# Big tiles placed first, one aggregation moved, six dummy matmuls taken out

**Profile.** One profiled execution on the slowest core, in us unless ns is written; L12 is line 12 of the kernel. 1 busy time (PEld: TensorE's weight loads), 2 busy tenths in 40 slices (PEclk: granted clock), 3 DMA queues, 4 the chain that ended last, 5 costly groups with the idle time before them and its releaser, 6 DMA issues.

```text
span 59.6 us, 1338 instructions; the slowest of 8 cores (59.1 to 59.6 us)
## 1 busy us (share of the span) xinstructions
PE 53.1 (89%) x497; PEld 43.7 (73%) x497; DVE 31.6 (53%) x92; ACT 27.2 (46%) x66; POOL 34.2 (57%) x40
## 2 busy tenths in 40 slices
PE   2999998999999992929999999998999999999930
PEld 0435874558478862319999999978999999999920
DVE  1996366799950877642203999997403112060620
ACT  0822268501367990045990817354090826355000
POOL 3964500419999950310599999979999981000000
PEclk9999999999999999999999999999999999999999
DMA  0661179999980008996997500000000000000011
GB/s 0 171 149 25 14 198 371 146 245 294 308 251 3 0 11 212 258 258 206 290 267 173 119 25 11 5 0 0 0 0 0 0 0 0 11 0 0 0 44 44
DMA packets 2902, 6.12 MB, mean 103 GB/s; under 512 B 576, under 2 KB 1600, under 8 KB 2896
## 3 DMA queue, kind: packets, MB, share of 16 engines
q1 hardware_dynamic: 2576, 5.86, 37.7%
q10 hardware_dynamic: 288, 0.15, 0.9%
q0 software_dynamic: 32, 0.04, 0.5%
HBM read 5.91 MB, written 0.13 MB: 101 GB/s over the span
## 4 chain that ended last, share of the span: by engine, by line
PE 60%; DVE 21%; POOL 7%; issue 4%; ACT 4%
PE psum L841 18%; PE psum L653 8%; POOL exp_neg_z L244 5%; PE psum L705 4%; PE psum L711 3%; PE psum L829 3%; PE psum L830 3%; PE psum L831 3%; PE psum L730 3%; PE psum L723 3%; DVE beats L566 2%; DVE beats L576 2%; DVE psum L464 2%; ACT probT L332 2%; DVE gated_top L600 2%
## 5 line engine op out<-in xcount | busy, mean ns | idle before, releaser
L374 ACT ACTIVATE act<-psum,small 128x256 f32<-128x256 f32 x36 | 14.1, 475 | 12.6 <-PE psum L831 12.2
L841 PE MATMUL psum<-w_raw,act 128*128 128x128 f32 x144 | 17.5, 276 | 0.4 <-DVE moe L621 0.4
L841 PEld LDWEIGHTS psum<-w_raw,act 128*128 128x128 f32 x144 | 16.8, 192 | 0.6 <-DVE moe L621 0.6
L252 POOL TENSOR_TENSOR w_low<-w_raw,w_high 128x512 fp32r<-128x512 f32 x9 | 11.5, 1286 | 0.0
L621 DVE SCALAR_TENSOR_TENSOR moe<-psum,weight,moe 128x128 f32<-128x128 f32 x16 | 4.9, 346 | 12.0 <-PE psum L841 12.0
L829 PE MATMUL psum<-f_high,w_high 128*128 128x256 f32 x32 | 9.7, 303 | 0.0
L831 PE MATMUL psum<-f_low,w_high 128*128 128x256 f32 x32 | 9.0, 282 | 0.0
L830 PE MATMUL psum<-f_high,w_low 128*128 128x256 f32 x32 | 9.0, 282 | 0.0
L248 POOL CAST w_high<-w_raw 128x512 fp32r<-128x512 f32 x9 | 5.6, 625 | 5.3 <-DMA w_raw<-wffn_in 5.3
L653 PE MATMUL psum<-idle 128*128 128x512 bf16 x17 | 6.3, 543 | 1.1 <-DVE idle L396 1.1
L830 PEld LDWEIGHTS psum<-f_high,w_low 128*128 128x128 f32 x32 | 6.1, 191 | 0.0
(11 more groups left out here) (121 smaller groups left out, 77.0 us busy)
## 6 DMA issues: line engine op xcount, KB each, us to landing
w_raw<-wffn_in SPq DMA_DIRECT2D x9, 512.0 KB, 7.6
bd_rows<-bd_in SPq DMA_DIRECT2D x1, 576.0 KB, 12.2
x<-x_in SPq DMA_DIRECT2D x1, 128.0 KB, 3.0
ctxT<-ctxT_in ACTq DMA_DIRECT2D x1, 128.0 KB, 2.8
wkq<-wkq_in SPq DMA_DIRECT2D x1, 128.0 KB, 2.7
out<-moe SPq DMA_DIRECT2D x2, 64.0 KB, 1.6
wv<-wv_in SPq DMA_DIRECT2D x1, 64.0 KB, 4.2
wo<-wo_in SPq DMA_DIRECT2D x1, 64.0 KB, 4.7
```

Source lines behind the costliest of these rows:

```text
L252: g.tensor_tensor(w_low[:, i, :], w_raw[:, i, 0:F], w_high[:, i, :].bitcast(f32), ALU.subtract).then_inc(s_wl, 1)
L374: a.activation(act[:, n % ACT_SLOTS, :], up_psum(n), ACT.Gelu, bias=bu[:, n:n + 1]).then_inc(s_ge, 1)
L841: last = mm(y_psum(i, b), act[:, (FC * i + c) % ACT_SLOTS, seq(b)], w_raw[:, i, F + P * c:F + P * (c + 1)], start=(c == 0), stop=(c == FC ...
```

**Timings so far.**

- time, median of 3 (range): 61.32 us (61.17 to 61.32)
- the profiled execution: its time, its span: 61.36 us, 59.6 us (8 cores: 59.1 to 59.6)
- TensorE matmuls busy: 53.1 us, 89% of the span, 497 instructions
- VectorE, ScalarE, GpSimd busy: 31.6, 27.2, 34.2 us
- granted TensorE clock, by core: 0.998 to 1.0
- idle of VectorE's running sum (L621), waiting for L841: 12.0 us

**Reference program.**

```python
x = x + tanh(g_xattn[0]) * xattn(layernorm(x), ctx, ctx, mask, Wq, Wk, Wv, Wo)   # 16 heads of 8
x = x + tanh(g_ffn[0])   * ffn(layernorm(x), ...)

def ffn(x):                      # 8 experts, hidden size 512, and one shared expert
    scores = sigmoid(x @ gate_w.T + gate_bias)
    top_scores, top_idx = top_k(scores, 2); top_scores /= top_scores.sum(-1) + 1e-6
    w = scatter(top_scores at top_idx)                      # token x expert
    a1 = gelu(einsum('th,efh->etf', x, Wu) + bu)
    y  = einsum('etf,ehf->eth', a1, Wd) + bd
    return einsum('te,eth->th', w, y) + 0.1 * (gelu(x @ sWu.T + sbu) @ sWd.T + sbd)
```

**Patch.** Three things. The big tiles that engines stream, and the big weight tiles, are allocated first in SBUF, ahead of the small ones; each of them holds a multiple of 512 bytes on a partition, so the next one starts at a multiple of 64 as well. Before, tiles of 4, 296, 176 or 1,056 bytes on a partition stood ahead of them. In the second layer norm the first sequence's statistics are aggregated before the second's are awaited, and a wait that an earlier piece of the same sequence had already made is left out in `turn_o`. The six matmuls of `keep_clock` ahead of `transpose_f` are taken out.

```diff
+        w_raw = sb("w_raw", [P, E1, 2 * F], f32)
+        w_high, w_low = sb("w_high", [P, E1, F], f32r), sb("w_low", [P, E1, F], f32r)
+        f = sb("f", [P, TOK], f32)
+        f_high, f_low = sb("f_high", [P, TOK], f32r), sb("f_low", [P, TOK], f32r)
+        act = sb("act", [P, ACT_SLOTS, TOK], f32)
+        ctxT, wkq, wv = sb("ctxT", [P, TOK], f32), sb("wkq", [P, 2 * D], f32), sb("wv", [P, D], f32)
+        wo = sb("wo", [P, D], f32)
+        q_parts, k_parts = sb("q_parts", [P, GROUPS, TOK], f32r), sb("k_parts", [P, GROUPS, TOK], f32r)
+        probT = sb("probT", [P, UNITS, GROUPS * P], f32)
+        x = sb("x", [P, NB, D], f32)
         identf, identb = sb("identf", [P, P], f32), sb("identb", [P, P], bf16)
...
@@ turn_o
-                dve.wait_ge(s_ex, UNITS - 2 if b else 1)
+                if first % STRIPS == 0:
+                    dve.wait_ge(s_ex, UNITS - 2 if b else 1)
                 dve.wait_ge(s_pv, first + count)
@@ norm2_stats
                 for b in range(NB):
                     dve.wait_ge(s_o, b + 1)
                     v.bn_stats(stats[:, NB + b, :], x2_psum[b]).then_inc(s_st, 1)
-                for b in range(NB):
                     dve.wait_ge(s_st, NB + b + 1)
                     v.bn_aggr(mean_var[:, NB + b, :], stats[:, NB + b, :]).then_inc(s_mv, 1)
@@
             project_o(1)
-            keep_clock(6, into=3)
             transpose_f(0)
             transpose_f(1)
```

More of the change, by code:

```diff
@@ L73, in build @@
         bd_rows, weighed = sb("bd_rows", [P, E1, D], f32), sb("weighed", [P, NB, E1, D], f32)
-        ctxT, wkq, wv = sb("ctxT", [P, TOK], f32), sb("wkq", [P, 2 * D], f32), sb("wv", [P, D], f32)
         wk, wq = wkq[:, 0:D], wkq[:, D:]
-        wo = sb("wo", [P, D], f32)
-        w_raw = sb("w_raw", [P, E1, 2 * F], f32)
-        w_high, w_low = sb("w_high", [P, E1, F], f32r), sb("w_low", [P, E1, F], f32r)
         tanh_gates = sb("tanh_gates", [P, 2], f32)
@@ L82, in build @@
         idle = sb("idle", [P, P], bf16)
-        x = sb("x", [P, NB, D], f32)
         stats, mean_var = sb("stats", [P, 2 * NB, 6], f32), sb("mean_var", [P, 2 * NB, 2], f32)
@@ L90, in build @@
         q_low, k_low = sb("q_low", [P, TOK], f32r), sb("k_low", [P, TOK], f32r)
-        q_parts, k_parts = sb("q_parts", [P, GROUPS, TOK], f32r), sb("k_parts", [P, GROUPS, TOK], f32r)
         values = sb("values", [P, NB, HEADS, VC], f32)
@@ L96, in build @@
         maxT_high, maxT = sb("maxT_high", [P, NB, P], f32r), sb("maxT", [P, NB, P], f32r)
-        probT = sb("probT", [P, UNITS, GROUPS * P], f32)
         inv_sum = sb("inv_sum", [P, UNITS, QB], f32)
@@ L103, in build @@
         xn2, centred = sb("xn2", [P, NB, D], f32), sb("centred", [P, D], f32)
-        f = sb("f", [P, TOK], f32)
-        f_high, f_low = sb("f_high", [P, TOK], f32r), sb("f_low", [P, TOK], f32r)
-        act = sb("act", [P, ACT_SLOTS, TOK], f32)
         gelu_probe = sb("gelu_probe", [P, 1], f32)
```

**Outcome.** The edit cost 2.1% of the run time.

The kernel with the change takes 62.82 us (median of 4, 62.51 to 62.97) against 61.32 us (61.17 to 61.73) before: ratio 1.021, 95% interval 1.016 to 1.026. It is slower by 1.5 us, outside the forecast range. Two executions of the kernel before in the second group of experiments (65.22 and 66.84 us, with cores at 0.90 to 0.96 of the clock) are left out of the comparisons.

What follows compares the result with a forecast made beforehand. The prediction took one chain, from second output projection to first expert, to bound the kernel, with TensorE busy almost without a break behind it. 61.32 - 0.05 (aggregation) - 0.3 (alignment) gave about 61.0 us, range 60.3 to 62.3.

Steps and rivals of the forecast that it cites:

- the likeliest case: Whole kernel faster, at about 61.0 us, chance 0.47; taking the six dummies out ahead of the transposes saves nothing directly.
- the chain: Second output projection, statistics, GpSimd's power for the inverse deviation, normalizing, transposes, first expert: said to bound the kernel around the change.
- The other side's price: Clock falls to 1.2 GHz in TensorE's 2.0 us idle stretch; first twelve up matmuls 1.5 us longer, 62.8 us; slower: 0.26.
- The dropped wait: VectorE's wait left out was on something long done: 0.
- The aggregation: First of two aggregations, moved into VectorE's 0.4 us wait for the second statistics: 0.05 us off, at most 0.15.
- The alignment: Up matmuls, 127 ns each against 106 for down: 1.0 us if unaligned operands slow them, else nothing; 0.3 us put.
- a slack of 0.4 us: TensorE waits 0.4 us for VectorE's running sum; shortening the routing alone can give back at most that.

Runs made afterwards that it cites:

- the second group of experiments: Follow-up runs that share one set of runs of the kernel before, measured there at 61.39 us (61.44 us in the first group).

**Why the prediction was wrong.**

**The main cause.** The prediction took for the likeliest case that the granted clock would stay at 1.0 although the idle stretch of TensorE grew from 0.7 to 2.0 us. It fell to 1.2 GHz on all eight cores. With the whole change and the six dummies put back the kernel took 60.84 us at a clock of 1.000, without them 62.82 us; with the dummies alone taken out of the kernel before it took 63.37 us against 61.44, at a clock of 0.944 to 0.972. The six dummy matmuls are worth 1.9 to 2.0 us, and all of the slowdown is theirs. The step that failed is to have priced the dummies by their place on the chain. It is true that nothing waited for them (they ended at 25.29 us, and the transposes started at 26.03, released by the normalizing) and that taking them away saves nothing directly. But what they did was to keep TensorE busy, and that was counted as a lesser chance (0.26 for slower) on the ground that the profile of before showed 1.0 throughout. A profile in which dummies run cannot show the clock without them; its record was evidence that they sufficed, not that they were superfluous.

The Trainium skill, in TensorE: Matmul & The Clock Gate, Part 1, says that a hardware block sets the array's clock by how busy TensorE has been recently, and that half rate is the default state, which activity lifts. By that rule the dummies would be what holds the clock, and the traces agree: on the slowest core the fall stands in the stretch from 24 to 26 us in which TensorE was busy for 0.18 us. On three other cores of the same execution it came between 27 and 28 us, when TensorE had taken up work again at full clock.

**The other side's price.** The prediction named the way to the slower side, the fall of the clock to 1.2 GHz, and put it at 62.8 us: the first twelve up matmuls at half clock, 1.5 us more. The measured time is 62.82 us, but that the two agree is luck: errors cancelled. On the slowest core the low clock lasted until about 32 us and also covered the two transposes, the gate logits and most of the second expert's up matmuls: the stretch from the first transpose to the first down projection grew from 4.26 to 6.75 us, by 2.49 us. TensorE's former wait of 0.4 us for the running sum took some of that up. And 0.5 us of gain on VectorE, next, were not foreseen.

**The dropped wait.** The change leaves out two waits of VectorE, one ahead of the second transpose of each sequence (`turn_o`). They were put at 0, since the semaphore had long been reached. Leaving out only the one ahead of the last transpose took 0.50 us off (60.89 against 61.39 us), leaving out only the other 0.37 us (61.02). The trace of before had the sign: an idle stretch of 0.32 us on VectorE, on the chain, with "issue" as its releaser.

```profile
22.02 0.47 DVE L464 STREAM_TRANSPOSE psum<-psum 128x256 f32<-128x256 f32 x1 [0.32 <-issue]
```

A satisfied semaphore says that the wait doesn't last, not that the instruction is free, nor that a stream with one instruction less runs as before. The larger part of the gain, 0.3 us, is not the wait's own, as it came with either of the two left out; what made it stays open.

**The aggregation.** Running the first sequence's aggregation ahead of the second's statistics was put at 0.05 us and at most 0.15. It was not run alone; by the traces it gave nothing: 0.55 us from the second statistics to the instruction behind the aggregations, before and after. The whole change with the dummies back took 60.84 us (0.60 below the kernel before), and one wait left out alone 60.89 us (0.50 below), so that aggregation, placing and the other wait together are worth about 0.1 us beside it, less than either run's own spread.

**The alignment.** Placing the big tiles first was put at 0.3 us, a figure between nothing and the 1.0 us that it would give if an unaligned operand were what keeps the up matmuls at 127 ns each, where down matmuls take 106. The pace of the up matmuls did not move (twelve in 1.52 us with either placing), and the placing alone took 61.33 against 61.44 us, ratio 0.9973 with an interval of 0.9948 to 0.9997. So the new addresses don't explain the difference between 127 and 106 ns; they are worth 0.1 to 0.2 us, with 0.3 just inside the interval. A look at the group of twelve would have told more: its first matmul is 0.20 us from the next, the others are 0.12 us apart. Why they are was not tested.

**What held.** The prediction said that TensorE has a slack of 0.4 us, its wait for the running sum that hangs on the routing. That was read rightly: the slack absorbed part of the loss, and with the dummies back, at full clock, 0.35 us of it stayed, as routing and experts moved forward together.

**What to carry to other kernels.**

Work that nobody reads is not priced by the chain: ask which state it holds, and test it alone before it is taken out with other changes, which here hid 0.6 us of gain behind a loss of 1.9 us. Half a filling can be worth almost nothing (62.68 us with three dummies, 62.82 with none) where the slowest of eight cores sets the time. And an idle stretch on the chain put down to "issue" is worth one run that leaves out a redundant instruction near it, even where the arithmetic of the waits says zero.

**What the runs showed of the hardware that was not expected.**

- With an idle stretch of 1.39 us before the transposes and three dummies ahead of it, seven cores fell to 1.2 GHz and one stayed at 2.4 GHz, in one execution of one program. Which core stayed changed between executions.
- With no dummies the cores of one execution lost either about 0.03 or about 0.056 of the mean clock (0.969 to 0.972, or 0.943 to 0.944), nothing between: on the second kind the clock was low for twice as long. The four cores of the second kind had the longest spans (60.4 to 61.2 against 60.0 to 60.3 us).
- On core 0 of that execution the clock fell between 27 and 28 us, after 2.04 us of idle time and then two transposes and several up matmuls at full clock.
- An idle stretch of 0.31 to 0.33 us on VectorE, the same on all eight cores, vanished when one wait was left out of its stream, whether it stood at the stretch itself or five vector operations ahead of it.
